# Low parts of a table: two subtractions of 512 columns instead of four of 256

## The diff under test

A subtraction covers one half of a table (4 chunks, 512 columns, one PSUM bank) instead of a quarter of it (2 chunks, 256 columns). It stands behind the fourth and the eighth compare instead of behind every second one, and the wait for the mirror of its half moves with it. The semaphore steps, and so all other engines' waits, keep their counts.

```diff
-LO_EVERY = 2
+LO_EVERY = CHUNKS_1H // 2
...
                     if c % LO_EVERY == LO_EVERY - 1:
 
-                        half, last_of_half = divmod(c // LO_EVERY, 2)
-                        if not last_of_half:
-                            dve.wait_ge(hi_mirrored, 2 * i + half + 1)
-                        piece = slice((c + 1 - LO_EVERY) * D, (c + 1) * D)
-                        place = (c + 1 - LO_EVERY) * D - half * width // 2
-                        lo = nc.vector.tensor_tensor(table_lo[:, i % 2, piece], table_raw[:, i % RAW, piece],
-                                                     hi_mirror[half][0:PARTS_1H, place:place + LO_EVERY * D],
-                                                     ALU.subtract)
-                        if last_of_half:
-                            lo.then_inc(lo_halves, 1)
+                        half = c // LO_EVERY
+                        dve.wait_ge(hi_mirrored, 2 * i + half + 1)
+                        piece = slice(half * width // 2, (half + 1) * width // 2)
+                        nc.vector.tensor_tensor(table_lo[:, i % 2, piece], table_raw[:, i % RAW, piece],
+                                                hi_mirror[half][0:PARTS_1H, :], ALU.subtract).then_inc(lo_halves, 1)
```

## The computation

```python
e = jnp.stack([tbl_0[ids[:, 0]], ..., tbl_25[ids[:, 25]]], axis=1)       # (512, 26, 128)
combined = jnp.concatenate((dense[:, None, :], e), axis=1)               # (512, 27, 128)
inter = jnp.einsum('bfd,bgd->bfg', combined, combined)
z = jnp.concatenate((dense, inter[:, iu, ju]), axis=1)                   # 351 pairs above the diagonal
h = jnp.concatenate([z, dense], axis=1)                                  # (512, 607)
h = jnp.maximum(h @ W_top1 + b_top1, 0.0)                                # 512 wide
h = jnp.maximum(h @ W_top2 + b_top2, 0.0)                                # 256 wide
y = h @ W_top3
```

## Baseline

| | |
|---|---|
| time, median of 3 runs | 115.59 us (115.25 to 116.82) |
| time of the profiled execution | 115.52 us |
| its span | 113.7 us |
| PE busy | 98.9 us (87%) |
| VectorE (DVE) busy | 64.5 us (57%) |
| ScalarE (ACT) busy | 51.5 us (45%) |
| GpSimd (POOL) busy | 62.9 us (55%) |
| granted PE clock | full speed in every slice |
| share of the ending chain | PE 43%, DVE 23%, DMA 14%, ACT 7% |
| its first lines | DVE compares (L588) 17%, DVE subtractions (L597) 5% |

### Profiler output for the unedited kernel

How to read it: one execution, slowest core, us unless ns; L and a number is a source line. 1 busy time by engine, 2 the same in 40 slices (tenths; PEclk the granted TensorE clock), 3 DMA queues, 4 the chain that set the end, 5 groups by cost and what they waited for, 6 DMA issues and landing times.

```text
span 113.7 us, 2525 instructions
## 1 busy us (share of the span) xinstructions
PE 98.9 (87%) x989; PEld 81.6 (72%) x989; DVE 64.5 (57%) x166; ACT 51.5 (45%) x92; POOL 62.9 (55%) x73
## 2 busy tenths in 40 slices
PE   4946999999999999949999997997999978995792
PEld 4714757485756758749996976996889958993780
DVE  0309999999999999997559950402310201221023
ACT  5051727748567594876499605124114322220120
POOL 2777777777777677777777777777200000144000
PEclk9999999999999999999999999999999999999999
DMA  1879999999999867499983331244323200042000
GB/s 29 227 177 221 245 238 246 244 231 236 216 233 229 209 174 229 102 295 270 203 277 123 81 81 46 75 120 132 87 58 93 49 0 0 6 131 66 0 6 4
DMA packets 8584, 16.18 MB, mean 142 GB/s; under 512 B 4383, under 2 KB 4652, under 8 KB 8571
## 3 DMA queue, kind: packets, MB, share of 16 engines
q1 hardware_dynamic: 6459, 11.73, 41.3%
q0 software_dynamic: 2112, 4.28, 14.8%
HBM read 14.51 MB, written 1.50 MB: 141 GB/s over the span
## 4 chain that ended last, share of the span: by engine, by line
PE 43%; DVE 23%; DMA 14%; ACT 7%; SPq 5%; issue 5%; ACTq 0%
DVE onehot L588 17%; PE gram_bank L409 12%; DMA table_raw<-tbl 9%; PE onehot_bank L382 7%; PE layer_bank L437 6%; PE onehot_bank L378 6%; PE onehot_bank L451 5%; DVE table_lo L597 5%; PE transpose_bank L394 3%; DMA pair_scratch<-gram_rows 3%; ACT table_hi L507 3%; PE layer_bank L423 3%; SPq L305 3%; DMA pairs<-pair_scratch 2%; ACT emb L547 2%
## 5 line engine op out<-in xcount | busy, mean ns | idle before, releaser
L351 POOL DMA_INDIRECT rows<-tbl,gather_ids x61 | 59.3, 972 | 19.5 <-issue 18.3
L588 DVE TENSOR_SCALAR onehot<-match_ids,row_numbers 125x512 fp32r<-125x512 int16 (+1 forms) x96 | 43.0, 488 | 3.8 <-DMA match_ids<-onehot_ids 3.6
L378 PE MATMUL onehot_bank<-onehot,table_hi 125*128 125x512 f32 (+1 forms) x96 | 30.6, 429 | 4.5 <-DVE onehot L588 3.6
L378 PEld LDWEIGHTS onehot_bank<-onehot,table_hi 125*128 125x128 f32 x96 | 17.8, 197 | 14.5 <-DVE onehot L588 10.9
L597 DVE TENSOR_TENSOR table_lo<-table_raw,layer_bank 125x256 fp32r<-125x256 f32 x48 | 19.5, 406 | 6.0 <-ACT layer_bank L514 5.8
L382 PE MATMUL onehot_bank<-onehot,table_lo 125*128 125x512 f32 (+1 forms) x96 | 22.8, 379 | 0.0
L507 ACT CAST table_hi<-table_raw 125x1024 fp32r<-125x1024 f32 (+1 forms) x13 | 12.8, 985 | 20.9 <-PE onehot_bank L382 11.3
L382 PEld LDWEIGHTS onehot_bank<-onehot,table_lo 125*128 125x128 f32 x96 | 17.1, 190 | 3.1
L409 PE MATMUL gram_bank<-emb 128*54 128x54 f32 x512 | 14.2, 215 | 3.7 <-ACT emb L547 1.8
L409 PEld LDWEIGHTS gram_bank<-emb 128*54 128x54 f32 x512 | 13.5, 129 | 4.8 <-ACT emb L547 2.5
L514 ACT COPY layer_bank<-table_hi 125x512 f32<-125x512 f32 x24 | 14.2, 599 | 1.1 <-DVE table_lo L597 0.7
(11 more groups left out here) (26 smaller groups left out, 38.5 us busy)
## 6 DMA issues: line engine op xcount, KB each, us to landing
table_raw<-tbl SPq DMA_DIRECT2D x11, 448.0 KB
pair_scratch<-gram_rows SPq DMA_DIRECT2D x14, 91.1 KB
match_ids<-onehot_ids SPq DMA_DIRECT2D x2, 512.0 KB, 11.6
rows<-tbl,gather_ids POOLq DMA_INDIRECT x61, 6.4
w_pairs<-w_pairs SPq DMA_DIRECT2D x1, 702.0 KB
table_raw<-tbl SPq DMA_DIRECT2D x11, 52.0 KB
pairs<-pair_scratch SPq DMA_DIRECT2D x14, 39.0 KB
w_dense_parts<-w_dense SPq DMA_DIRECT2D x1, 512.0 KB
```

The source lines that it names most:

```text
L351: pool.indirect_dma_start(rows[:, FIRST_ROW[t] + slot - 1, :], None, tables[GATHER_TABLES[slot - 1]], bass.IndirectOffsetOnAxis(ap=gather_ ...
L378: nc.tensor.matmul(bank[:, served(i)], table_hi[:, i % 2, c * D:(c + 1) * D], onehot[:, i % 2, c, served(i)], start=(c == 0), stop=False)
L588: nc.vector.tensor_scalar(onehot[:, i % 2, c, served(i)], match_ids[0:PARTS_1H, i, served(i)], row_numbers[:, c:c + 1], None, ALU.is_equal ...
```

## On the chip

Change in run time: -4.8%.

| | before | after |
|---|---|---|
| time, median of 10 runs each | 116.04 us | 111.97 us |
| ratio, 95% interval | | 0.952 (0.942 to 0.961) |
| profiled execution | 115.52 us | 110.35 us |
| its span | 113.7 us | 108.5 us |

The change makes the kernel 4.8% faster. The changed kernel's runs spread more (109.63 to 118.66 us, with a mean granted PE clock from 1.00 down to 0.93), and the ratio compares the fast runs alone, three of the changed kernel, which is why it shows a larger gain than the quotient of the medians (0.965). No profile of one of its long runs was kept, so what makes the spread wider stays open.

What follows compares the result with a forecast made beforehand. VectorE was taken to bound the kernel from about 18 to 46 us, later TensorE except at table 10. About 1.4 us before gram 0 and 0.7 at table 10 summed to 2.1, taken as 2.0: 113.6 us, range 112.7 to 115.1.

Steps and rivals of the forecast that it cites:

- the sum: Whole kernel: the gains of waits, subtractions and table 10 together, 2.1 us, taken as 2.0.
- TensorE has slack to follow, VectorE sets the pace: About 18 to 46 us: VectorE is never idle, TensorE waits for it and has slack to follow over tables 2 to 7.
- The subtraction: Each half table: VectorE held 0.60 us instead of 0.64, 0.08 to 0.1 a table, 0.45 us over tables 2 to 7.
- the strongest way to end slower: A 512-column PSUM read against ScalarE's mirror writes holds VectorE 0.85 us, a table takes 5.4 us, time 116.2 us.
- The compares: Before a subtraction: two compares take 0.93 us together, a length read from the profile before.
- The mirror wait moved off the compares: Tables 0 to 2: compares three and four no longer stand behind the mirror wait, putting VectorE 0.93 us ahead.
- Table 2's subtraction cannot start sooner than 18.53: Tables 1 and 2: mirrors wait for data by DMA, so the subtraction at 18.53 cannot start sooner.
- The milder loss that was feared: Later tables' loads, released a microsecond earlier, delay table 2's arrival and eat the first gain, leaving 114.6 us.
- Table 10: Two 384-column compares (0.74 us) move into VectorE's 1.25 us idle time; TensorE becomes the bound, about 0.7 us remain.
- Nothing depends on a fixed arrival: Behind gram 1: nothing depends on a fixed arrival, so the rest shifts as a whole.
- forecast 1.4 up to gram 0: Tables up to gram 0: moved waits and merged subtractions let gram 0 come about 1.4 us earlier.

## Looking back

### Why the prediction was wrong: a cost paid by VectorE for each gather

The prediction was 113.6 us, 2 us faster; 111.97 us were measured, the change brought 4.8%, and 5.2 us of span in the profiled runs. The main cause was not in the sum: in the kernel before, GpSimd's gathers stretched one compare in two from 473 to 606 ns, and with four compares in a row behind a 512-column subtraction they take 486 ns (median), the longest 556. With GpSimd idle (its gathers left out, the rows filled with a constant at the start) the old order takes 4.50 us a table instead of 5.00, and the change then moves gram 0 by 2.18 us only; with the gathers it moves it by 4.79. Gram 0 is TensorE's first block of pair products, the first point behind this stage. Of those 4.8 us, 2.6 hang on GpSimd by this comparison, and 2.3 if one counts only from table 2's first subtraction on (3.87 us gained with gathers, 1.59 without), behind the start that the fills disturbed.

- "TensorE has slack to follow, VectorE sets the pace": right. From 24.6 to 31 us of the changed kernel VectorE and TensorE are both busy for 6.40 of 6.40 us, so at 4.36 us a table that slack is used up.
- The subtraction: right in size. It was said that a half would hold VectorE 0.60 us instead of 0.64; it measured 0.60, not the 0.85 of the strongest way to end slower.
- The compares: this step failed. Their 0.93 us a pair was taken from the trace as a fixed cost and carried over. The trace itself had both lengths: 473 and 606 ns within each pair, 0.79 us a pair at table 2 in the chain of waits, and the 384-column compares at a steady 407 ns (median). Four now take 1.58 us, not 1.86: 0.28 us a half, 0.56 a table. Over the 36 compares from table 2's first subtraction to table 6's last that makes 2.5 us (an estimate, 36 times 0.465 less 0.395), which the sum had put at nothing.
- The mirror wait moved off the compares: right. At table 0 VectorE finished its low part 0.93 us earlier (12.49 to 11.56 us). That this is the forecast's 0.93 is in part luck: its first subtraction started 0.26 us later than before (8.69 against 8.43), and the shorter work behind it made up for that. With the waits put back behind the second and sixth compare, gram 0 started 1.1 us later than in the changed kernel.
- "Table 2's subtraction cannot start sooner than 18.53": wrong by 0.92 us; it started at 17.61, since the table's DMA let ScalarE begin at 15.48 us instead of 16.41. No run here isolates why; the same conversion began at 15.10 to 15.18 us in the two other variants of the new order that kept the gathers, and between 14.4 and 16.4 us in the four without them. In both kernels VectorE was busy until 0.05 us or less before that subtraction, so the earlier table was of use only because VectorE was ahead too. The milder loss that was feared, a later arrival of this table, came the other way round.
- Table 10: the mechanism was right. VectorE's wait there shrank from 1.25 to 0.60 us and TensorE no longer waits for its compares. But the 0.7 us of this term did not arrive: from gram 0 to gram 1 the kernel took 19.30 us before and 19.25 after, for the reason in the next point. With GpSimd idle the same stretch shrank from 19.17 to 18.24 us, 0.93.
- "Nothing depends on a fixed arrival": wrong, and it worked against the gain. The gathers now end later and TensorE waits for them before gram 1, as the row shows:

```profile
63.17 0.63 PE L394 MATMUL transpose_bank<-identity,rows 128*128 128x128 f32 x4 [0.76 <-DMA rows<-tbl,gather_ids]
```

With GpSimd idle, gram 1 starts at 63.64 instead of 64.49 us, though gram 0 is no earlier: about 0.8 us was given back to the gathers.

How the forecast would have stood without GpSimd: the two orders with GpSimd idle differ by 2.58 us in the medians and by 2.97 in the two profiled runs, which had the same mean clock (0.955 and 0.953), and the sum said 2.1. By its terms, the stretch from table 2 to gram 0 gained 1.59 us (forecast 1.4 up to gram 0) and that from gram 0 to gram 1 0.93 (forecast 0.7); the other 0.59 at table 2's first subtraction fell in the disturbed start. The model of waits and fixed costs was about right; what it lacked was the neighbour.

What the two engines contend for is not shown by these runs. That it is GpSimd's own work, and not the transfers that it starts, is shown: with as many rows loaded by SyncE instead, 16.17 MB moved in all against 16.18, the compares took 482 ns. The Trainium skill, SBUF — State Buffer, section "Who interferes with whom", says that a VectorE instruction in a mode that uses two ports (`tensor_scalar` can enter one) and a GpSimd instruction exclude each other, and that issue order decides who is blocked. The traces agree in that either side can pay: VectorE 0.13 us on a compare of 0.47, or a gather 1.88 us instead of 0.94, ending 0.21 us after VectorE has gone on from its fourth compare to the subtraction. They differ in that no compare was blocked for a whole gather of 0.94 us. Subtractions, which have one input in PSUM, were never longer in the old order with gathers (401 ns mean) than with GpSimd idle (414 ns).

What stays open: why the old rhythm of 1.13 us locks to the gathers' 1.25 with VectorE paying, while the same order with 384 columns (0.99 us) is hardly stretched. That is read from the traces and was not tried on its own. With the two 256-column subtractions kept, but back to back behind the same four compares, long compares (up to 644 ns) came back in two of three halves and gram 0 started at 47.24 us, so the number and place of the subtractions matter beyond their own cost, and by what rule is open. The totals of the two partial variants, 113.8 us with the early waits and 113.2 us with the split subtractions, are blurred by a clock that fell at their end; only their rows up to gram 0 are used.

### What to carry to other kernels

When one instruction has two lengths in a trace, find out which neighbour makes the difference before multiplying its mean: here half of the gain lay in it. If VectorE and GpSimd's DMA work run side by side, compare VectorE's period with GpSimd's; equal periods (1.25 and 1.25 us here) are a sign that one is dragging the other, and a longer run of like instructions may turn the cost over to the engine off the path. Then look who waits for that engine: the gathers, once paced by VectorE, came to hold up gram 1 by 0.8 us.

### What the runs showed of the hardware

In the changed kernel a compare of 512 int16 columns took 486 ns and one of 384 took 406 (medians): 0.62 ns a column. With GpSimd idle, a subtraction with a PSUM input went from 414 to 677 ns for 256 more: 1.03 ns a column.

GpSimd's plain fills of SBUF slowed compares far more than its gathers did. In the new order with the fills at the start, VectorE's first four compares:

```profile
4.67 2.89 DVE L585 TENSOR_SCALAR onehot<-match_ids,row_numbers 125x512 fp32r<-125x512 int16 x4 [3.49 <-DMA match_ids<-onehot_ids]
...
18.52 1.67 DVE L585 TENSOR_SCALAR onehot<-match_ids,row_numbers 125x512 fp32r<-125x512 int16 x4
```

2.89 us beside fills, 1.67 us with GpSimd idle.

TensorE's clock fell to half after 4.0 us of idling before gram 0 in one variant, which cost 2.3 us there (5.76 against 3.44 us), and near the end in others, behind the wait for the last pairs (4.39 and 4.57 us against 2.94). The wait alone does not decide it: it was 1.84 and 1.86 us there, and 1.91 us in the changed kernel's profile, whose clock stayed at full speed. In the two variants with fills the clock stood at half from 10 to 15 us, after waits of TensorE for a compare of 1.76 and 1.27 us; the two kernels with gathers had waits of 2.17 and 1.76 us there and kept full speed.
